# Cross attention in pairs of units: values as the stationary operand, the scaled probabilities of two units as the moving one

## The chip, the cores and the metric

One Trainium2 chip, eight cores, one launch. The metric is the device time of the slowest core in microseconds (us), as the median over runs. Two cores share one batch entry and do the same work on it until the last matrix product of the program, in which each computes half of the output columns; no core writes to another.

## The reference, cut to what matters

The program is two perceiver layers of three sublayers each on x (4 x 64 x 1024) and a context (4 x 1024 x 1024). The change touches only the cross attention of the second layer:

```python
x = x + _L1_xattn_ref(_layernorm(x), ctx, Wq, Wk, Wv, Wo)

def _L1_xattn_ref(latents, context, Wq, Wk, Wv, Wo):
    hidden_states = concatenate([context, latents], axis=1)      # 1024 + 64 keys
    q = (latents @ Wq).reshape(b, 64, 4, 8, 128)                 # 32 heads of 128, 4 key/value heads
    k = (hidden_states @ Wk).reshape(b, 1088, 4, 128)
    v = (hidden_states @ Wv).reshape(b, 1088, 4, 128)
    scores = einsum('bqhgd,bkhd->bhgqk', q, k) / sqrt(128)
    attn = softmax(scores)
    out = einsum('bhgqk,bkhd->bqhgd', attn, v)
    return out.reshape(b, 64, 4096) @ Wo
```

Queries, keys, values and probabilities are each kept as a bf16 high part and a bf16 low part (the remainder), and a product is the sum of three: high by high, high by low, low by high (the table PAIRS).

## The kernel before, in words

Every engine has its own written-out list of instructions; semaphores join them. The order below is that of the code, and there is no scheduler.

**Weights.** SP loads a stream of chunks of 1 MB into a ring of 9 slots (`ring`). The chunks come in the order in which TensorE uses them, and SP loads into a slot once TensorE has released it (`w_used`, counted up by the last matmul on each chunk, L184 in `natural_chunk`). Around the change the stream holds 16 chunks of Wq, 16 of Wo (`wox`), then 40 for the next sublayer (k1, v1, q1, wd1).

**The attention loop.** 32 heads of 64 queries are handled as 16 units (`UNITS`) of two heads, so that a unit has 128 rows of probabilities over 1088 keys. Four units share a key/value head. Per unit n:

- TensorE turns the probabilities `probx` (f32, rows are queries) into key-major form with 9 transposes against the identity (L811), in three groups q: 4, 4 and one of 64 keys (banks 5, 6, 7).
- ScalarE casts each group to its bf16 high part `pTx[0]` (L1154); VectorE subtracts it from the group and leaves the low part `pTx[1]` (L1438).
- TensorE meanwhile computes the scores of unit n + 2 (L743, 6 matmuls of 512 columns) and the output chunk of unit n - 2 (L184, 8 matmuls on one chunk of Wo), then waits for the low parts (`px_lo`) and issues 27 value products (L821): stationary is the turned probability block, moving are 128 columns of values. The result has queries as rows.
- VectorE takes the maximum of the scores of n + 2 (L1412), combines it with that of the latent keys (L1417), adds the two halves of the row sum (L1440), takes the reciprocal (L1442), and scales the product of the unit by it (L1448) into `orow`.
- TensorE turns `orow` (L792, `turn_out`, between the transposes of the next unit), and ScalarE copies the result to `ox` (L1131), the operand of the output chunk.
- ScalarE computes the exponentials of unit n + 1 (L1124, L1126) after its casts of unit n.

What stands ahead of the loop: VectorE's last operations are the low part of the last queries (L1380), the maximum of unit 1 (L1412, L1417) and the maxima of the last eight latent blocks (L1407, from scores that TensorE computes at L752 and ScalarE copies at L1108). TensorE's first transposes wait for `ex_done`, the exponentials of unit 0.

GpSimd works through scale tables of the last sublayer meanwhile (L588 to L592, groups of 288 columns), which are used some 150 us later.

What stands behind the loop: output chunks 14 and 15, the residual (L1330), a layer norm, and the chunks of the next sublayer.

Of the kernel before, what the change touches and what calls it, by code (L numbers as in the profile page):

```python
# [19 lines left out]
F32 = mybir.dt.float32  # L20
# [3 lines left out]
ALU = mybir.AluOpType  # L24
# [4 lines left out]
P = 128  # L29
# [14 lines left out]
KTX = NKX // P + 1  # L44
# [63 lines left out]
def build(nc, a, y_d):  # L108
    with ExitStack() as ctx:
# [227 lines left out]
        def kv_vector(n):  # L337
# [39 lines left out]
        qx = [c3(HX * S).rearrange("p (h t) -> p h t", h=HX) for _ in range(2)]  # L377
        qrow3 = [c3(HALF, F32) for _ in range(2)]
# [10 lines left out]
        pTx = [ca3(KTX * P).rearrange("p (t c) -> p t c", t=KTX) for _ in range(2)]  # L389
        orow = [ca3(P, F32) for _ in range(2)]  # L390
# [8 lines left out]
         px_lo, pv_done, o_ready, ot_done, ox_done) = sems(  # L399
            "xl_done qrow_done trq_done qx_hi qx_lo latkv_done latv_hi latv_lo krow_ready trk_done latk_hi "  # L400
            "latk_lo lat_done lat_kept lat_max sx_done mx_step den_step nmax_ready ex_done px_done px_hi "
            "px_lo pv_done o_ready ot_done ox_done")
# [4 lines left out]
        pv_block, out_block = bank(7)[:, 256:384], bank(7)[:, 128:256]  # L407
# [187 lines left out]
        def _(_m):  # L595
# [192 lines left out]
            def turn_out(n):  # L788
                M.wait_ge(o_ready, n + 1)
                if n >= 1:  # L790
                    M.wait_ge(ox_done, n)
                M.transpose(out_block, orow[n % 2], ident[:]).then_inc(ot_done, 1)  # L792

            def output_chunk(c):
                landed(M, FIRST["wox"] + c)
                M.wait_ge(ox_done, c + 1)
# [6 lines left out]
            for n in range(UNITS):  # L803
                M.wait_ge(ex_done, n + 1)
                for q in range(3):
                    if q == 2 and n >= 1:
                        turn_out(n - 1)
                    for kk in range(1 if q == 2 else 4):
                        kt = 4 * q + kk
                        keys = slice(kt * P, min((kt + 1) * P, NKX))  # L810
                        ins = M.transpose(key_block(q)[:, kk * P:(kk + 1) * P], probx[n % 2][:, keys], ident[:])  # L811
                    ins.then_inc(px_done, 1)
                if n + 2 < UNITS:
                    scores(n + 2)
                if n >= 2:
                    output_chunk(n - 2)
                M.wait_ge(px_lo, 3 * n + 3)
                for kt in range(KTX):
                    rows = 64 if kt == KTX - 1 else P
                    for pi, (a_, w) in enumerate(PAIRS):  # L820
                        ins = M.matmul(pv_block, pTx[a_][0:rows, kt, :], vx[w][0:rows, kt, (n // 4) * P:(n // 4 + 1) * P],  # L821
                                       start=(kt == 0 and pi == 0), stop=(kt == KTX - 1 and pi == 2),
                                       skip_group_check=True)
                ins.then_inc(pv_done, 1)
            turn_out(UNITS - 1)
            output_chunk(UNITS - 2)
            output_chunk(UNITS - 1)


# [189 lines left out]
        def _(_a):  # L1019
# [109 lines left out]
            def out_columns(n):  # L1129
                A.wait_ge(ot_done, n + 1)  # L1130
                A.copy(ox[:, 2 * n:2 * n + 2, :], out_block.rearrange("p (h t) -> p h t", h=2)).then_inc(ox_done, 1)  # L1131
# [15 lines left out]
            for n in range(UNITS):  # L1147
                for q in range(3):
                    A.wait_ge(px_done, 3 * n + q + 1)
                    k = 1 if q == 2 else 4  # L1150
                    rows = 64 if q == 2 else P
                    if q == 2 and n >= 1:
                        out_columns(n - 1)
                    A.copy(pTx[0][0:rows, 4 * q:4 * q + k, :], key_block(q).rearrange("p (k c) -> p k c", k=k)  # L1154
                           ).then_inc(px_hi, 1)
                if n + 1 < UNITS:
                    exponent(n + 1)
            out_columns(UNITS - 1)


# [48 lines left out]
        def _(_v):  # L1209
# [221 lines left out]
            V.wait_ge(lat_max, 2)  # L1431
            for n in range(UNITS):
                s = n % 2
                for q in range(3):
                    V.wait_ge(px_hi, 3 * n + q + 1)
                    k = 1 if q == 2 else 4
                    rows = 64 if q == 2 else P
                    V.tensor_tensor(pTx[1][0:rows, 4 * q:4 * q + k, :], key_block(q).rearrange("p (k c) -> p k c", k=k),  # L1438
                                    pTx[0][0:rows, 4 * q:4 * q + k, :], ALU.subtract).then_inc(px_lo, 1)
                V.tensor_tensor(den[:, s:s + 1], esum[:, s, 0:1], esum[:, s, 1:2], ALU.add).then_inc(den_step, 1)  # L1440
                V.wait_ge(den_step, 2 * n + 1)
                V.reciprocal(rden[:, s:s + 1], den[:, s:s + 1]).then_inc(den_step, 1)  # L1442
# [3 lines left out]
                V.wait_ge(den_step, 2 * n + 2)  # L1446
                V.wait_ge(pv_done, n + 1)
                V.tensor_scalar(orow[s], pv_block, rden[:, s:s + 1], None, ALU.mult).then_inc(o_ready, 1)  # L1448
# [225 lines left out]
```

## Time and profile before

| | us |
|---|---|
| median of 3 runs | 503.78 |
| lowest and highest of them | 502.92, 507.86 |
| the profiled execution, whole | 505.32 |
| its span on the slowest core (core 4) | 503.5 |
| spans of the other cores | 494.8 to 501.3 |

The span is that from the first to the last instruction of a core; the device time of the same execution is 1.8 us longer. The trace has one row for a group of equal instructions: start in us from the start of the span, duration of the group in us, engine, line, operation, output and inputs, count, and in brackets the idle time ahead of it and what ended it. PE is TensorE's matmuls, PEld its weight loads, DVE VectorE, ACT ScalarE, POOL GpSimd. A matmul's duration contains the way through the array; the pitch from one start to the next is what it occupies.

### The profile page before, as it was taken

What the parts mean: (1) busy time and instruction counts of PE and PEld (TensorE: products, weight loads), DVE (VectorE), ACT (ScalarE), POOL (GpSimd) and SP (SyncE); (2) the same over time, 40 slices, a digit from 0 to 9 for tenths busy, and PEclk for the clock granted to TensorE, in tenths of its full rate; (3) what the DMA queues carried; (4) which work ended last, traced back from release to release, by engine and by line L of the source; (5) the groups of instructions that cost most, each with busy time, mean ns of one, the idle gap of its engine ahead of it and who ended that gap; (6) DMA issues with size and microseconds to landing.
All of it is one profiled execution on the core that took longest, in us unless ns stands there. A gap on an engine that the chain in (4) does not pass through costs nothing.

```text
span 503.5 us, 7033 instructions; the slowest of 8 cores (494.8 to 503.5 us)
## 1 busy us (share of the span) xinstructions
PE 450.7 (90%) x2935; PEld 217.0 (43%) x2957; DVE 275.8 (55%) x455; ACT 128.6 (26%) x253; POOL 64.2 (13%) x80
## 2 busy tenths in 40 slices
PE   2598999999999899999999969998867869989997
PEld 1364845737444244555666633333322224222263
DVE  2478463585440534855555430127752986989862
ACT  3375123303021134644444420221101010010000
POOL 0000000000026868880000000000000000000000
PEclk9889999999999899999999998999999987999999
DMA  8999999246189999975555578999999920000000
GB/s 197 321 331 267 341 341 339 111 162 257 36 322 311 295 307 336 331 258 169 167 169 171 178 275 246 323 330 339 337 341 348 356 91 1 1 1 0 1 1 10
DMA packets 17858, 109.75 MB, mean 218 GB/s; under 512 B 3459, under 2 KB 3875, under 8 KB 5387
## 3 DMA queue, kind: packets, MB, share of 16 engines
q1 hardware_dynamic: 17107, 104.82, 62.7%
q0 software_dynamic: 720, 4.49, 2.9%
q8 instruction: 23, 0.38, 0.3%
q14 instruction: 8, 0.07, 0.0%
HBM read 109.17 MB, written 0.13 MB: 217 GB/s over the span
## 4 chain that ended last, share of the span: by engine, by line
PE 66%; DMA 17%; DVE 13%; ACT 2%; issue 1%; SPq 1%; DVEq 0%
PE ps L184 20%; DMA ring<-in_stream 17%; PE ps L311 8%; PE ps L314 7%; PE ps L978 7%; PE ps L821 5%; PE ps L811 3%; PE ps L743 3%; DVE ring L1511 3%; PE ps L921 2%; PE ps L1009 2%; DVE ring L1325 1%; DVE region_a L1391 1%; DVE region_a L298 1%; PE ps L961 1%
## 5 line engine op out<-in xcount | busy, mean ns | idle before, releaser
L184 PE MATMUL ps<-ring,xT 128*64 128x512 f32 (+1 forms) x480 | 108.2, 596 | 4.0 <-DMA ring<-in_stream 2.9
L1511 DVE TENSOR_TENSOR ring<-region_a,ps 128x918 f32<-128x918 int16 (+1 forms) x48 | 52.0, 1107 | 19.8 <-PE ps L921 18.4
L311 PE MATMUL ps<-region_a 128*128 128x256 bf16 x384 | 47.7, 283 | 16.6 <-DVE region_a L298 14.7
L184 PEld LDWEIGHTS ps<-ring,xT 128*64 128x64 f32 x480 | 33.6, 140 | 62.7 <-issue 52.6
L311 PEld LDWEIGHTS ps<-region_a 128*128 128x128 bf16 x384 | 38.5, 102 | 26.7 <-DVE region_a L298 15.1
L978 PE MATMUL ps<-ring,xT 128*64 128x459 f32 (+1 forms) x192 | 46.8, 583 | 0.0
L314 PE MATMUL ps<-region_a 128*128 128x512 bf16 x184 | 45.6, 394 | 0.9 <-issue 0.7
L184 PE MATMUL ps<-ring,region_b 128*64 128x512 f32 x128 | 31.0, 605 | 8.6 <-DMA ring<-in_stream 8.5
L1154 ACT CAST region_a<-ps 128x512 bf16<-128x512 f32 (+1 forms) x48 | 21.4, 482 | 45.4 <-PE ps L811 45.4
L184 PE MATMUL ps<-ring,region_a 128*64 128x512 f32 x128 | 30.8, 604 | 0.0
L821 PEld LDWEIGHTS ps<-region_b,region_a 128*128 128x128 bf16 (+1 forms) x432 | 24.1, 97 | 14.8 <-issue 9.7
L1438 DVE TENSOR_TENSOR region_a<-ps,region_a 128x512 bf16<-128x512 f32 (+1 forms) x48 | 23.7, 548 | 11.7 <-ACT region_a L1154 11.7
L298 DVE TENSOR_TENSOR region_a<-ring,region_a 128x1024 bf16<-128x1024 f32 x16 | 19.0, 1221 | 19.9 <-ACT region_a L290 19.9
L821 PE MATMUL ps<-region_b,region_a 128*128 128x128 bf16 (+1 forms) x432 | 28.5, 219 | 0.8 <-DVE region_a L1438 0.8
L314 PEld LDWEIGHTS ps<-region_a 128*128 128x128 bf16 x192 | 19.0, 102 | 21.6 <-issue 3.8
L340 DVE TENSOR_TENSOR region_b<-ps,region_b 128x512 bf16<-128x512 f32 x16 | 10.7, 687 | 22.4 <-ACT region_b L335 22.4
L569 POOL DMA_DIRECT2D stage<-in_s_gu x10 | 6.0, 602 | 127.8 <-DVE x L1364 125.4
L335 ACT CAST region_b<-ps 128x512 bf16<-128x512 f32 x16 | 9.1, 590 | 50.8 <-PE ps L311 27.9
L290 ACT CAST region_a<-ring 128x1024 bf16<-128x1024 f32 x16 | 16.1, 1044 | 19.5 <-DMA ring<-in_stream 19.5
L743 PE MATMUL ps<-region_b,region_c 128*128 128x512 bf16 x82 | 20.3, 379 | 0.7
L921 PE MATMUL ps<-region_c,region_a 24*128 24x459 bf16 (+1 forms) x96 | 16.6, 371 | 4.7 <-DVE ring L1511 4.7
L811 PE MATMUL ps<-ident,region_a 128*128 128x128 f32 x144 | 20.8, 279 | 0.0
(202 smaller groups left out, 514.8 us busy)
## 6 DMA issues: line engine op xcount, KB each, us to landing
ring<-in_stream SPq DMA_DIRECT2D x96, 1024.0 KB, 16.0
region_a<-in_qw POOLq DMA_DIRECT2D x1, 2752.0 KB, 15.3
ring<-in_stream SPq DMA_DIRECT2D x4, 512.0 KB, 7.3
stage<-in_s_gu POOLq DMA_DIRECT2D x9, 144.0 KB, 7.2
region_b<-in_qd SPq DMA_DIRECT2D x1, 512.0 KB
x<-in_x SPq DMA_DIRECT2D x1, 256.0 KB, 11.1
region_c<-in_bias SPq DMA_DIRECT2D x1, 256.0 KB
region_b<-in_qd SPq DMA_DIRECT2D x1, 176.0 KB
```

Source lines behind the costliest of these rows:

```text
L184: ins = M.matmul(out[half(h), 0:n], lhs(c * kts + k), w[:, k, h * n:(h + 1) * n], start=(first and k == 0), stop=(last and k == kts - 1), ...
L298: V.tensor_tensor(lo[:, c], slot(g)[:, c], hi[:, c], ALU.subtract).then_inc(split_lo_done, 1)
L311: ins = M.matmul(out[:, hh * 256:(hh + 1) * 256], wkv[w][:, k, head * P:(head + 1) * P], ctxT[a_][:, c % 2, k, :], start=(f and hh == 0), ...
L314: ins = M.matmul(out, ctxT[a_][:, c % 2, k, (r - 2) * P:(r - 1) * P], wkv[w][:, k, 512:1024], start=f, stop=l, skip_group_check=True)
L743: ins = M.matmul(bank(2 * (n % 2) + q), qx[a_][:, 2 * n:2 * n + 2, :].rearrange("p h t -> p (h t)"), kx[w][:, n // 4, q * 512:(q + 1) * 51 ...
L811: ins = M.transpose(key_block(q)[:, kk * P:(kk + 1) * P], probx[n % 2][:, keys], ident[:])
L821: ins = M.matmul(pv_block, pTx[a_][0:rows, kt, :], vx[w][0:rows, kt, (n // 4) * P:(n // 4 + 1) * P], start=(kt == 0 and pi == 0), stop=(kt ...
L921: ins = M.matmul(bank(expand_bank(i) + h)[0:rows, 0:w], lhs, rhs, start=True, stop=True, skip_group_check=True)
L978: ins = M.matmul(gu_bank(m, q)[half(jh), 0:w], xT[:, j, :], w_slot(t)[:, jh, 0:w], start=(j == 0), stop=(j == PACK - 1), skip_group_check= ...
L1154: A.copy(pTx[0][0:rows, 4 * q:4 * q + k, :], key_block(q).rearrange("p (k c) -> p k c", k=k)).then_inc(px_hi, 1)
L1438: V.tensor_tensor(pTx[1][0:rows, 4 * q:4 * q + k, :], key_block(q).rearrange("p (k c) -> p k c", k=k), pTx[0][0:rows, 4 * q:4 * q + k, :], ...
L1511: V.tensor_tensor(w_slot(i)[0:rows, :, 0:w], code, ps[0:rows, expand_bank(i):expand_bank(i) + 2, 0:w], ALU.mult).then_inc(weight_made, 1)
```

## The change

In the loop, units are handled in pairs g (units 2g and 2g + 1).

- The probabilities are scaled before they are turned: VectorE adds the row sums, takes the reciprocal and multiplies the 128 x 1088 f32 block `probx` in place (`scaled_probs(n)`). TensorE's transposes of a unit wait for that (`probs_scaled`) where they waited for the exponentials. `scaled_probs(0)` stands behind the maxima of the latent blocks, `scaled_probs(n + 1)` at the end of VectorE's work on unit n.
- `pTx` is twice as wide (256 columns for each block of keys): an even unit fills the left half, an odd unit the right one.
- The value products are issued in odd units alone: 27 matmuls for a pair, stationary the values (128 x 128), moving the 256 columns of both units. The result has head dimensions as rows, as `ox` wants it, so that `turn_out`, `orow` and the scaling of the product go. ScalarE copies 256 columns to `ox` (`out_columns(g)`), at the end of its work on the odd unit.
- The output chunks 2g - 2 and 2g - 1 are both issued in the even unit 2g, behind the scores; the last two stand behind the loop as before. The third group of transposes of an even unit waits for the copy to `ox`, since both use bank 7.

```diff
-        pTx = [ca3(KTX * P).rearrange("p (t c) -> p t c", t=KTX) for _ in range(2)]
-        orow = [ca3(P, F32) for _ in range(2)]
+        pTx = [r.rearrange("p (t c) -> p t c", t=KTX) for r in (ca3(KTX * 2 * P), Carve(region_c, at_qrow3 * 2)(KTX * 2 * P))]
...
             for n in range(UNITS):
-                M.wait_ge(ex_done, n + 1)
+                M.wait_ge(probs_scaled, n + 1)
                 for q in range(3):
-                    if q == 2 and n >= 1:
-                        turn_out(n - 1)
+                    if q == 2 and n >= 2 and n % 2 == 0:
+                        M.wait_ge(ox_done, n // 2)
...
                 if n + 2 < UNITS:
                     scores(n + 2)
-                if n >= 2:
-                    output_chunk(n - 2)
+                if n % 2 == 0:
+                    if n >= 2:
+                        output_chunk(n - 2)
+                        output_chunk(n - 1)
+                    continue
                 M.wait_ge(px_lo, 3 * n + 3)
...
-                        ins = M.matmul(pv_block, pTx[a_][0:rows, kt, :], vx[w][0:rows, kt, (n // 4) * P:(n // 4 + 1) * P],
+                        ins = M.matmul(pv_block, vx[w][0:rows, kt, (n // 4) * P:(n // 4 + 1) * P], pTx[a_][0:rows, kt, :],
...
-            turn_out(UNITS - 1)
-            output_chunk(UNITS - 2)
-            output_chunk(UNITS - 1)
+            for c in range(UNITS - 2, UNITS):
+                output_chunk(c)
...
-            def out_columns(n):
-                A.wait_ge(ot_done, n + 1)
-                A.copy(ox[:, 2 * n:2 * n + 2, :], out_block.rearrange("p (h t) -> p h t", h=2)).then_inc(ox_done, 1)
+            def out_columns(g):
+                A.wait_ge(pv_done, g + 1)
+                A.copy(ox[:, 4 * g:4 * g + 4, :], pv_block.rearrange("p (h t) -> p h t", h=4)).then_inc(ox_done, 1)
...
                 if n + 1 < UNITS:
                     exponent(n + 1)
-            out_columns(UNITS - 1)
+                if n % 2:
+                    out_columns(n // 2)
...
             V.wait_ge(lat_max, 2)
+            def scaled_probs(n):
+                s = n % 2
+                V.wait_ge(ex_done, n + 1)
+                V.tensor_tensor(den[:, s:s + 1], esum[:, s, 0:1], esum[:, s, 1:2], ALU.add).then_inc(den_step, 1)
+                V.wait_ge(den_step, 2 * n + 1)
+                V.reciprocal(rden[:, s:s + 1], den[:, s:s + 1]).then_inc(den_step, 1)
+                V.wait_ge(den_step, 2 * n + 2)
+                V.tensor_scalar(probx[s], probx[s], rden[:, s:s + 1], None, ALU.mult).then_inc(probs_scaled, 1)
+
+            scaled_probs(0)
             for n in range(UNITS):
...
-                V.wait_ge(den_step, 2 * n + 2)
-                V.wait_ge(pv_done, n + 1)
-                V.tensor_scalar(orow[s], pv_block, rden[:, s:s + 1], None, ALU.mult).then_inc(o_ready, 1)
+                if n + 1 < UNITS:
+                    scaled_probs(n + 1)
```

VectorE at the entry of the loop and in its unit 0, before (L1407 is the maxima of the latent blocks, L1438 the low parts, L1412 and L1417 the maximum of unit 2, L1448 the scaling of the product):

```order
122 L1407 TENSOR_REDUCE st<-region_c 128x8
123 L1438 TENSOR_TENSOR region_a<-ps,region_a 128x512 x2
124 L1438 TENSOR_TENSOR region_a<-ps,region_a 64x128
125 L1440 TENSOR_TENSOR st<-st 128x1
126 L1442 RECIPROCAL st<-st 128x1
127 L1412 TENSOR_REDUCE st<-ps 128x1
128 L1417 TENSOR_SCALAR st<-st 128x1
129 L1448 TENSOR_SCALAR region_a<-ps,st 128x128
```

The same place of VectorE now (L1402 is the maxima of the latent blocks, L1443 the low parts, L1407 and L1412 the maximum of unit 2, L1434 the scaling of the probabilities):

```order
122 L1402 TENSOR_REDUCE st<-region_c 128x8
123 L1430 TENSOR_TENSOR st<-st 128x1
124 L1432 RECIPROCAL st<-st 128x1
125 L1434 TENSOR_SCALAR region_a<-region_a,st 128x1088
126 L1443 TENSOR_TENSOR region_c<-ps,region_a 128x4x128 x2
127 L1443 TENSOR_TENSOR region_c<-ps,region_a 64x128
128 L1407 TENSOR_REDUCE st<-ps 128x1
129 L1412 TENSOR_SCALAR st<-st 128x1
130 L1430 TENSOR_TENSOR st<-st 128x1
131 L1432 RECIPROCAL st<-st 128x1
132 L1434 TENSOR_SCALAR region_a<-region_a,st 128x1088
```

Sum, reciprocal and scaling of unit 0 now stand ahead of all low parts, and those of unit 1 behind the maximum of unit 2.

TensorE in units 2 and 3, before (L811 and L792 are transposes, L743 scores, L184 an output chunk, of which one row is 4 matmuls for each half, L821 value products):

```order
L811 MATMUL ps<-ident,region_a 128x128 x8
L792 MATMUL ps<-ident,region_a 128x128
L811 MATMUL ps<-ident,region_a 64x128
L743 MATMUL ps<-region_b,region_c 128x512 x6
L184 MATMUL ps<-ring,region_a 64x512 x4
L821 MATMUL ps<-region_b,region_a 128x128 x27
```

Units 2 and 3 of TensorE now (L805 are the transposes, L818 the value products; the three rows of products ahead of the last stand for nine such pairs of rows):

```order
L805 MATMUL ps<-ident,region_a 128x128 x8
L805 MATMUL ps<-ident,region_a 64x128
L743 MATMUL ps<-region_b,region_c 128x512 x6
L184 MATMUL ps<-ring,region_a 64x512 x8
L805 MATMUL ps<-ident,region_a 128x128 x8
L805 MATMUL ps<-ident,region_a 64x128
L743 MATMUL ps<-region_b,region_c 128x512 x6
L818 MATMUL ps<-region_a,region_b 128x256 x2
L818 MATMUL ps<-region_c,region_b 128x256
```

The output chunk that stood between the scores and the products of an odd unit has moved to the even unit.

## Rows read from the trace of the kernel before

**Rows 1.** The page, part 4: the chain that ended last, by engine.
```profile
PE 66%; DMA 17%; DVE 13%; ACT 2%; issue 1%; SPq 1%; DVEq 0%
```

**Rows 2.** Stretches: us, busy time of PE, PEld, DVE, ACT, POOL; clock, DMA share, GB/s.
```profile
200.60:294.00 93.40, 91.41 (x786) 55.93 (x795) 53.37 (x127) 44.09 (x124) 22.47 (x30) 1.00 0.65 210
...
302.00:403.00 101.00, 86.27 (x422) 30.39 (x424) 43.98 (x93) 15.03 (x30) 0.00 (x0) 0.98 0.98 328
```

**Rows 3.** The chain of waits in order of time, in the loop: start, us, what.
```profile
230.97 1.87 PE ps L184 x8
232.83 1.72 PE ps L821 x27
...
237.09 1.87 PE ps L184 x8
...
288.34 1.02 PE ps L811 x8
...
291.44 1.73 PE ps L821 x27
294.01 3.61 PE ps L184 x16
```

**Rows 4.** The timeline of one unit in the middle of the loop.
```profile
234.48 0.86 PEld L811 LDWEIGHTS ps<-ident,region_a 128*128 128x128 f32 x8
...
235.17 1.07 ACT L1154 CAST region_a<-ps 128x512 bf16<-128x512 f32 x2 [3.30 <-PE ps L811]
...
235.79 1.48 DVE L1438 TENSOR_TENSOR region_a<-ps,region_a 128x512 bf16<-128x512 f32 x3 [0.78 <-ACT region_a L1154]
...
237.19 0.14 DVE L1440 TENSOR_TENSOR st<-st 128x1 f32<-128x1 f32 x1
237.45 1.21 DVE L1412 TENSOR_REDUCE st<-ps 128x1 f32<-128x1024 f32 x1
...
237.79 0.20 ACT L1126 ACTIVATION_READ_ACCUMULATOR region_a<-region_c,st 128x1 f32 x1
...
238.69 0.21 DVE L1417 TENSOR_SCALAR st<-st 128x1 f32<-128x1 f32 x1
```

**Rows 5.** The timeline of the entry of the loop and units 0 and 1.
```profile
200.65 1.18 PE L811 MATMUL ps<-ident,region_a 128*128 128x128 f32 x9
...
201.47 0.69 DVE L1407 TENSOR_REDUCE st<-region_c 128x8 f32<-128x512 f32 x1
...
203.07 0.73 POOL L589 TENSOR_TENSOR stage<-stage,region_c 128x288 f32<-128x288 f32 x1
203.59 0.22 DVE L1440 TENSOR_TENSOR st<-st 128x1 f32<-128x1 f32 x1
...
205.44 1.09 PE L811 MATMUL ps<-ident,region_a 128*128 128x128 f32 x8
...
208.28 1.78 PE L821 MATMUL ps<-region_b,region_a 128*128 128x128 bf16 x27 [0.24 <-DVE region_a L1438]
```

**Rows 6.** Groups by line and shape: busy us, mean ns of one.
```profile
L1236 DVE TENSOR_SCALAR ring<-ring,st 128x2048 f32<-128x2048 f32 x4 | 5.1, 1286 | 0.1
...
L1230 DVE TENSOR_SCALAR ln<-ln,st 128x512 f32<-128x512 f32 x1 | 0.5, 486 | 0.0
...
L241 ACT COPY xT<-ps 128x256 f32<-128x256 f32 x6 | 2.2, 373 | 11.8 <-PE ps L229 11.8
```

**Rows 7.** The chain of waits early in the program, matmuls of 256 columns.
```profile
31.13 1.31 PE ps L311 x12
```

**Rows 8.** Stretches around an idle TensorE, core 4, columns as in rows 2.
```profile
170.00:172.00 2.00, 0.00 (x1) 0.03 (x1) 1.85 (x1) 0.00 (x0) 2.00 (x1) 1.00 1.07 363
172.00:175.70 3.70, 3.70 (x12) 1.06 (x12) 0.00 (x0) 0.59 (x1) 3.18 (x5) 0.54 0.97 299
...
301.90:305.10 3.20, 2.77 (x8) 1.04 (x10) 0.33 (x1) 0.05 (x1) 0.00 (x0) 0.50 0.87 275
```

**Rows 9.** The same after the same gap on core 0.
```profile
167.00:171.00 4.00, 4.00 (x26) 1.80 (x28) 1.42 (x3) 2.03 (x4) 3.48 (x5) 1.00 0.92 273
```

More of the change, by code:

```diff
@@ L377, in build @@
         qx = [c3(HX * S).rearrange("p (h t) -> p h t", h=HX) for _ in range(2)]
+        at_qrow3 = c3.at
         qrow3 = [c3(HALF, F32) for _ in range(2)]
@@ L398, in build @@
          latk_lo, lat_done, lat_kept, lat_max, sx_done, mx_step, den_step, nmax_ready, ex_done, px_done, px_hi,
-         px_lo, pv_done, o_ready, ot_done, ox_done) = sems(
+         px_lo, pv_done, probs_scaled, ox_done) = sems(
             "xl_done qrow_done trq_done qx_hi qx_lo latkv_done latv_hi latv_lo krow_ready trk_done latk_hi "
             "latk_lo lat_done lat_kept lat_max sx_done mx_step den_step nmax_ready ex_done px_done px_hi "
-            "px_lo pv_done o_ready ot_done ox_done")
+            "px_lo pv_done probs_scaled ox_done")
         def key_block(q):
             return bank(5 + q)[0:(64 if q == 2 else P), 0:(1 if q == 2 else 4) * P]
-        pv_block, out_block = bank(7)[:, 256:384], bank(7)[:, 128:256]
+        pv_block = bank(7)[:, 256:512]
         c4 = Carve(region_b)
@@ L786, in _ @@
             latents(1)
[L788 to L792, printed above, removed]
             def output_chunk(c):
                 landed(M, FIRST["wox"] + c)
-                M.wait_ge(ox_done, c + 1)
+                M.wait_ge(ox_done, c // 2 + 1)
                 if c == 0:
@@ L1151, in _ @@
                     rows = 64 if q == 2 else P
[L1152 to L1155, printed above, removed]
+                    A.copy(pTx[0][0:rows, 4 * q:4 * q + k, n % 2 * P:(n % 2 + 1) * P],
+                           key_block(q).rearrange("p (k c) -> p k c", k=k)).then_inc(px_hi, 1)
                 if n + 1 < UNITS:
                     exponent(n + 1)
-            out_columns(UNITS - 1)
+                if n % 2:
+                    out_columns(n // 2)
             ln_root(4)
@@ L1431, in _ @@
             V.wait_ge(lat_max, 2)
+            def scaled_probs(n):
[7 more added lines that the diff above has]
+            scaled_probs(0)
             for n in range(UNITS):
-                s = n % 2
                 for q in range(3):
@@ L1437, in _ @@
                     rows = 64 if q == 2 else P
[L1438 to L1442, printed above, removed]
+                    hi, lo = (t[0:rows, 4 * q:4 * q + k, n % 2 * P:(n % 2 + 1) * P] for t in pTx)
+                    V.tensor_tensor(lo, key_block(q).rearrange("p (k c) -> p k c", k=k), hi, ALU.subtract).then_inc(px_lo, 1)
                 if n + 2 < UNITS:
```

## The prediction

> **What bounds the kernel now.** I read the chain that ended last by engine first: TensorE is two thirds of it, DMA 17% [rows 1]. The stretches then say where each holds [rows 2]. In the attention loop (200.6 to 294) TensorE is busy 91.4 of 93.4 us and DMA only 0.65. Behind it (302 to 403) DMA is at 0.98 and 328 GB/s. It cannot start earlier: the ring is full when the loop ends, and each slot comes free when TensorE releases a chunk. So what the loop loses or gains shifts all that follows, one for one, and I compare the time at which output chunk 14 starts (294.01, rows 3).
>
> Inside the loop I read the chain in order of time [rows 3]. From 230.97 to 237.09 is one unit, 6.12 us, all TensorE: output chunk 1.87, value products 1.72, and 2.54 for ten transposes and six score matmuls. A transpose occupies 0.107 (0.86 for eight) [rows 4]. Nothing waits, so in the middle of the loop TensorE's own work is the bound. The timeline of a unit [rows 4], counted from its first transpose T = 234.48, shows what lies beneath: the casts start at T+0.69, the low parts at T+1.31, and the last of these ends at T+2.79. In unit 1, which has no output chunk, the products start at 208.28, 2.84 behind the unit's start at 205.44, and there TensorE does wait [rows 5]. That row is the model for every odd unit of the changed kernel.
>
> **The change, part by part.** All in us of TensorE's time, against the profiled execution.
>
> *Middle of the loop (units 2 to 13).* Even unit: transposes and scores without `turn_out` 2.54 - 0.11 = 2.43, two output chunks 3.74, together 6.17. Odd unit: the transposes and scores end at 2.43 too, but the low parts are there only at 2.84: a wait of 0.41 that an output chunk used to hide. Then 27 products of 256 columns. No such product is in the loop, but twelve bf16 matmuls of 256 columns, each with new weights, took 1.31 [rows 7], 0.109 each, so 2.95, against 2 x 1.72 before. Odd unit 5.79, pair 11.96 against 12.24: 0.28 saved, six times 1.7.
>
> *Does VectorE keep up?* It now has the scaling of 128 x 1088 f32 in each unit. Of two scalings in place by a column, 2048 elements take 1.286 and 512 take 0.486 [rows 6]: 0.52 ns an element, hence 0.79 for 1088. Its work in a unit: low parts done, the maximum (1.21) may start at T+2.71, ends T+3.92, the small step L1417 to T+4.16, sum and reciprocal 0.35 (0.26 from L1440 to L1412 in rows 4, and three hand-overs of 0.03), scaling to T+5.3, TensorE at T+5.4. The exponentials end at T+3.4 (the accumulator read at 237.79 is their last) and are not late. 5.4 is under 5.79 and 6.17, so in the middle it is covered, by 0.4 in an odd unit. If the scaling ran at half that rate (1.3), the odd unit would be 5.9.
>
> *Entry.* Here nothing covers it. Before, TensorE began to turn unit 0 at 200.65, the exponentials having been ready for long [rows 5]. Now the first scaling stands on VectorE behind the latent maxima, which run at 201.47 to 202.16. Sum and reciprocal to 202.5, scaling to 203.3, TensorE at 203.4: 2.8 lost.
>
> *Unit 0.* It has transposes and scores only, and then waits for the scaling of unit 1 behind the maximum of unit 2: 5.4, against 4.79 before (200.65 to 205.44): 0.6 lost, with 3.0 of idle.
>
> *Unit 1.* 5.79, against 1.72 + 2.84 = 4.56: 1.2 lost.
>
> *Units 14 and 15.* Unit 14: without scores, with two chunks, 0.96 + 3.74 + 0.15 = 4.85 against 4.83: nothing (without a maximum to take, VectorE is ready by then). Unit 15: no scores, no chunk, 5.79 against 4.83 (288.34 to 293.17) [rows 3]: 1.0 lost.
>
> *Exit.* Before 0.84 from the last product (293.17) to the output chunk (294.01): scaling, transpose, copy. Now one copy of 256 columns, 0.37 [rows 6], and about 0.23 around it: 0.2 saved.
>
> *New waits.* ScalarE waits for the products of the pair ahead of its copy; queued behind are the casts of the next even unit, which start 0.69 into it anyway, while the copy ends at about 0.55. TensorE's third group of transposes waits for the same copy and comes at 0.86. Neither costs. The output chunks release their slots in twos; DMA at 0.65 has room for it, nothing. No DMA is moved; SP's order is as before.
>
> Sum of these: 2.8 + 0.6 + 1.2 - 1.7 + 0 + 1.0 - 0.2 = 3.7 lost.
>
> *VectorE beside GpSimd.* GpSimd is at work until about 226, so beside the entry and units 0 to 3. The sum L1440, 0.14 long in the middle [rows 4], took 0.22 and ended at 203.81, with GpSimd's L589 (ended 203.80): it waited for it [rows 5]. The scaling is a far larger reader of the same memory. Bounds: 0, and for the entry and unit 0, where it is on the path, a wait for one GpSimd operation each; with 0.73 for the one shown, 1.5 in all. Some more may come in units 1 and 3. I take 1.0, in the upper half, since GpSimd is busy most of that time.
>
> The Trainium skill, page "SBUF — State Buffer", section "SBUF: two separate sides", has a rule that speaks against the change here: a VectorE operation that uses both of its ports and a GpSimd operation take the shared pair exclusively, and the loser waits for the whole of the other. L1440 beside L589 agrees; that a GpSimd operation with one input would hold the scaling too is shown by no row. By the rule each wait would be half an operation on average, some 0.4, and GpSimd's tables would come later, which nobody waits for.
>
> *The clock.* The change puts two idle stretches of some 3 us into TensorE's time, ahead of unit 0 and of unit 1. No matmul runs from 170 to 172 [rows 8], and then the granted clock was at 0.54 from 172 to 175.7, that is mostly the lower level of 1.2 GHz, and full again after. The same after the layer norm behind the loop (0.50 from 301.9). On core 0 the like stretch of 2.2 us was followed by a full clock [rows 9]; at this place the clock fell on five of eight cores, and behind the loop, after over 3 us, on all eight. So a fall is likely after each of the two. It lasts some 3.3 to 3.7 us, in which TensorE's work takes twice as long. In unit 0 that is at most 2.1 (the scores come later, and with them the maximum and the scaling), in unit 1 at most 1.8, and least if most of the stretch falls in idle time. Bounds 0 and 3.9; I take half, 1.9.
>
> Total: 3.7 + 1.0 + 1.9 = 6.6 slower. 505.32 + 6.6 = 511.9 for the profiled execution, which itself stood 1.5 above the median of the runs. From the median of 503.78 it is **510.4 us**.
>
> **The rivals.**
> - *A, the structure alone costs.* The clock holds, or falls where TensorE waits anyhow, and GpSimd hardly disturbs: 3.7 and a little, about 508.0. For it: the clock held on three cores after 2.2 us; in unit 0 more than half the time is idle and can take slow clock for nothing. Against it: the gaps are longer than 2.2.
> - *B, faster.* TensorE's work alone decides, because the low parts come sooner than I think when no `turn_out` and no copy stands between them, and the entry is hidden. A pair then needs 6.17 + 2.43 + 2.95 = 11.55, that is 0.69 less, over eight pairs 5.5 saved: 498.3. It decides if the low parts end by T+2.4 and the scaling of unit 0 before 200.6. Against it: in rows 4 the low parts run without a gap from the first cast on (1.48 for three), and VectorE's order puts the first scaling behind 202.16.
> - *C, the scaling runs at one element per cycle.* 1.3 in place of 0.79: 0.5 each at the entry and in unit 0, and 0.1 in seven odd units, 1.7 on top of 6.6, and with it more idle time: 512.3. Rows 6 speak against it, but those ran with GpSimd idle.
> - *D, the change doesn't halve the cost of the products.* If 27 wide products occupy as much as 54 narrow ones (3.44 for a pair), each odd unit is 0.49 longer, eight times 3.9: 514.3. Rows 7 speak against it; the moving tiles lie in two regions here.
>
> **How the numbers follow.** Forecast 0.55, A 0.22, B 0.05, C 0.13, D 0.05. A measurement of this kernel can tell about 1% (5.0 us) from no change. Faster by over 1%: B, 0.05. Within 1%, up to 508.8: most of A, 0.18, and the part of the forecast with little clock loss, 0.11, together 0.29. Slower: the rest, 0.66. The range reaches from 505.0, below A's by half of its entry cost, to 514.0, which holds C and leaves out D and B.
>
> **What the changed profile would show.** Right: the first transposes of the loop wait for VectorE, some 2.8 to 3.8 later behind the last latent scores than before; unit 0 about 5.4 or more; in the middle a pair of 11.96, with a wait of 0.4 for the low parts ahead of the products of each odd unit and none in the even; 27 products in 2.95; a scaling of 0.79 once GpSimd is done and longer before; output chunk 14 starting about 6 us later behind the entry; a clock near 0.5 for some 3 us in units 0 and 1; and the DMA stretch behind the loop as long as before. Wrong: a scaling near 1.3, a pair over 12.2 or near 11.5, a full clock in units 0 and 1 (then A), or a DMA stretch that became shorter and gave part of it back.

## The result, and the profile after

The changed kernel takes 512.11 us (median of 4, 511.79 to 520.6) against 503.77 (median of 4): a ratio of 1.015, with a 95% interval of 1.0109 to 1.0191. It is slower.

The experiments were timed in four groups, on other chips, where the kernel before stood at 502.8, 508.8, 505.1 and 510.7. In some executions of every kernel, and in most of the second and fourth group, a whole die has a lower clock behind the loop and the time is some per cent longer. So a ratio stands only beside its interval, and the verdicts go first by the traces, in which the middle of the loop repeats from core to core to 0.1 us (in experiment 4 to 0.5).

The profiled execution took 511.89; its slowest core is core 7. Page, parts 1 and 4:

```profile
PE 449.7 (88%) x2725; PEld 212.9 (42%) x2725; DVE 283.7 (56%) x455; ACT 129.2 (25%) x245; POOL 66.2 (13%) x80
...
PE 62%; DMA 20%; DVE 12%; ACT 3%; SPq 2%; issue 1%; DVEq 0%
```

Two hundred matmuls fewer (2725 against 2935), and hardly less busy time of TensorE, whose share of the chain fell from 66% [rows 1]. The chain of waits of core 7, in order of time, answers to rows 3: entry, units 0 and 1, one pair of the middle, and the end of the loop.

```profile
196.03 0.89 PE ps L752 x24
196.95 0.59 ACT region_c L1104
197.56 0.70 DVE st L1402
198.68 0.80 DVE region_a L1434
199.61 2.15 PE ps L805 x9
201.76 2.57 PE ps L743 x6
204.36 1.24 DVE st L1407
206.13 0.80 DVE region_a L1434
206.97 2.18 PE ps L805 x9
209.15 2.56 PE ps L743 x6
211.71 3.51 PE ps L818 x27
215.22 1.13 PE ps L805 x9
...
251.26 1.13 PE ps L805 x9
252.39 1.29 PE ps L743 x6
253.69 3.58 PE ps L184 x16
257.27 0.60 PE ps L805 x4
257.90 0.59 ACT region_a L1148
258.51 1.49 DVE region_c L1443 x3
260.05 3.22 PE ps L818 x27
263.27 1.13 PE ps L805 x9
...
294.80 3.24 PE ps L818 x27
298.57 3.67 PE ps L184 x16
```

The reader is to see three things. Ahead of 199.61 and again ahead of 206.97 the chain runs through ScalarE and VectorE: the latent maxima (L1402), the maximum (L1407) and the scaling (L1434), while TensorE stands still. The same nine transposes (L805) take 2.15 and 2.18 in units 0 and 1 and 1.13 later, the same six scores 2.57 and 2.56 against 1.29: TensorE at half its clock. And in the middle a pair is 12.01 (251.26 to 263.27), against 12.24.

The stretches of the same core give the clock: wait at the entry, unit 0, unit 1, units 2 to 13 (columns as in rows 2).

```profile
196.92:199.61 2.69, 0.00 (x1) 0.03 (x1) 2.27 (x6) 0.59 (x1) 2.27 (x3) 0.86 0.98 359
199.61:206.97 7.36, 4.71 (x15) 2.60 (x16) 4.03 (x8) 2.76 (x7) 5.51 (x7) 0.50 0.99 324
206.97:215.15 8.18, 8.18 (x42) 5.51 (x43) 4.21 (x8) 2.77 (x7) 7.01 (x10) 0.66 0.90 303
215.15:287.23 72.08, 69.98 (x440) 39.44 (x439) 46.47 (x96) 34.10 (x90) 10.65 (x13) 1.00 0.52 173
...
307.40:408.00 100.60, 86.15 (x420) 30.46 (x420) 43.59 (x92) 15.04 (x30) 0.00 (x0) 0.98 0.97 328
```

Unit 0 ran at 0.50 throughout, that is at 1.2 GHz, unit 1 at 0.66 on average. The DMA stretch behind the loop runs at the same 328 GB/s as before [rows 2]. Those two windows have bounds set by hand; between two events that every core has, the first and the last L184 on the chunks of the next sublayer, it takes 104.5 to 108.0 over the cores before (median 106.3) and 105.7 to 107.3 now (106.2). Nothing is given back there.

To compare cores and kernels I take from each core's trace the time from the end of the last chunk of queries (the last L184 ahead of the loop) to the start of output chunk 14, cut at the first transposes of units 0, 1, 2, 14 and 15. All in us; a range is over the eight cores.

| | to unit 0 | unit 0 | unit 1 | units 2 to 13 | unit 14 | unit 15 and exit | sum |
|---|---|---|---|---|---|---|---|
| before | 3.47 | 4.79 | 4.56 | 73.44 | 4.83 | 5.67 | 96.8 |
| after | 6.33 to 6.47 | 6.63 to 7.36 | 6.88 to 8.18 | 72.08 | 4.72 | 6.63 | 103.5 to 105.3 |

The median core loses 7.0 in this stretch (103.72 against 96.76). Core 7, the slowest of the execution, loses 8.5, and so does core 3, which is one of the fastest (span 504.0). The median time rose by 8.3, and the interval of the ratio, 5.5 to 9.6 us, takes in 7.0 as well as 8.5.

### The profile page after: what moved, and what is told of

Its sections match the earlier page's. It is cut to its first block, busy times and chain, and to the rows that moved or that the text cites. A ratio compares the mean times of both kernels' runs of the same rounds, so it can differ in the third digit from the quotient of the medians.

```text
span 510.1 us, 6537 instructions; the slowest of 8 cores (502.6 to 510.1 us)
## 1 busy us (share of the span) xinstructions
PE 449.7 (88%) x2725; PEld 212.9 (42%) x2725; DVE 283.7 (56%) x455; ACT 129.2 (25%) x245; POOL 66.2 (13%) x80
## 4 chain that ended last, share of the span: by engine, by line
PE 62%; DMA 20%; DVE 12%; ACT 3%; SPq 2%; issue 1%; DVEq 0%
PE ps L184 22%; DMA ring<-in_stream 20%; PE ps L974 7%; PE ps L311 6%; PE ps L314 5%; PE ps L818 5%; PE ps L805 3%; DVE ring L1511 3%; PE ps L743 3%; DVE region_c L1443 2%; PE ps L917 2%; PE ps L1005 2%; DVE ring L1320 1%; DVE region_a L1386 1%; PE ps L957 1%
## 5 line engine op out<-in xcount | busy, mean ns | idle before, releaser
L184 PE MATMUL ps<-ring,xT 128*64 128x512 f32 (+1 forms) x480 | 110.0, 605 | 6.6 <-ACT xT L241 4.2
L184 PEld LDWEIGHTS ps<-ring,xT 128*64 128x64 f32 x480 | 33.7, 141 | 67.6 <-issue 54.7
L311 PE MATMUL ps<-region_a 128*128 128x256 bf16 x384 | 45.9, 277 | 12.5 <-DVE region_a L298 12.5
L311 PEld LDWEIGHTS ps<-region_a 128*128 128x128 bf16 x384 | 37.5, 100 | 21.6 <-DVE region_a L298 13.0
L184 PE MATMUL ps<-ring,region_b 128*64 128x512 f32 x128 | 31.0, 605 | 12.1 <-DMA ring<-in_stream 12.1
L1443 DVE TENSOR_TENSOR region_c<-ps,region_a 128x512 bf16<-128x512 f32 (+1 forms) x48 | 23.8, 548 | 31.8 <-ACT region_a L1148 31.7
L184 PE MATMUL ps<-ring,region_a 128*64 128x512 f32 x128 | 29.2, 598 | 0.6 <-ACT region_a L1127 0.6
L818 PE MATMUL ps<-region_a,region_b 128*128 128x256 bf16 x144 | 25.1, 277 | 3.7 <-DVE region_c L1443 3.7
L1148 ACT CAST region_a<-ps 128x512 bf16<-128x512 f32 (+1 forms) x48 | 19.8, 481 | 31.8 <-PE ps L805 31.8
L314 PEld LDWEIGHTS ps<-region_a 128*128 128x128 bf16 x192 | 18.5, 99 | 20.4 <-issue 1.9
L743 PE MATMUL ps<-region_b,region_c 128*128 128x512 bf16 x96 | 25.9, 411 | 0.0
L805 PE MATMUL ps<-ident,region_a 128*128 128x128 f32 x144 | 21.2, 297 | 5.4 <-DVE region_a L1434 5.4
L805 PEld LDWEIGHTS ps<-ident,region_a 128*128 128x128 f32 x144 | 16.5, 147 | 13.5 <-DVE region_a L1434 9.2
L1407 DVE TENSOR_REDUCE st<-ps 128x1 f32<-128x1024 f32 x16 | 19.4, 1210 | 2.5 <-PE ps L743 2.5
```

The lines of the kernel that those rows point to most:

```text
L184: ins = M.matmul(out[half(h), 0:n], lhs(c * kts + k), w[:, k, h * n:(h + 1) * n], start=(first and k == 0), stop=(last and k == kts - 1), ...
L311: ins = M.matmul(out[:, hh * 256:(hh + 1) * 256], wkv[w][:, k, head * P:(head + 1) * P], ctxT[a_][:, c % 2, k, :], start=(f and hh == 0), ...
L314: ins = M.matmul(out, ctxT[a_][:, c % 2, k, (r - 2) * P:(r - 1) * P], wkv[w][:, k, 512:1024], start=f, stop=l, skip_group_check=True)
L743: ins = M.matmul(bank(2 * (n % 2) + q), qx[a_][:, 2 * n:2 * n + 2, :].rearrange("p h t -> p (h t)"), kx[w][:, n // 4, q * 512:(q + 1) * 51 ...
L818: ins = M.matmul(pv_block, vx[w][0:rows, kt, (n // 4) * P:(n // 4 + 1) * P], pTx[a_][0:rows, kt, :], start=(kt == 0 and pi == 0), stop=(kt ...
L1148: A.copy(pTx[0][0:rows, 4 * q:4 * q + k, n % 2 * P:(n % 2 + 1) * P], key_block(q).rearrange("p (k c) -> p k c", k=k)).then_inc(px_hi, 1)
```

## The experiments

All are made from the changed kernel.

**1. The first scaling early.**

```diff
             queries_lo(2)
+            scaled_probs(0)
             tables_kept(9)
             queries_lo(3)
             top(1)
             negated(1)
             latents_top(1)
             V.wait_ge(lat_max, 2)
-            scaled_probs(0)
```

> The changed kernel with the scaling of unit 0's probabilities moved up on VectorE, from behind the latent maxima to behind the low part of the third block of queries, where VectorE waits. Theory (the loss is at the entry and in units 0 and 1: the order on VectorE, the missing cover, and the lower clock behind the idle time): the first transposes follow the last latent scores at once (2.7 us won), unit 0 takes about 5.6 in place of 6.6 to 7.4 since no idle stretch lies ahead of it, unit 1 still 7.0; 3.9 in all, about 508.2 against 512.1. Rival 1 (GpSimd at the same memory stretches VectorE's work in units 0 and 1): only the 2.7 of the entry, 509.4. Rival 2 (what is won at the entry is waited for later, by DMA or ScalarE): 511 to 512.

506.33 us, ratio to the kernel before 1.0074 (1.0047 to 1.0101), where the changed kernel has 1.015. The time to unit 0 is 3.47 on every core, as before the change: 2.9 won, and not waited for later. Unit 0 takes 5.5 to 6.1, unit 1 still 6.8 to 7.2, sum 99.5 to 100.1, on the median core 3.8 less where 3.9 was expected. Rival 2 falls, and rival 1 as the whole account, since more than the entry was won; but the part of it on GpSimd is real. On core 1 the clock was at 1.00 all through unit 0, and yet it took 6.06; VectorE and GpSimd there:

```profile
196.29 0.69 DVE L1402 TENSOR_REDUCE st<-region_c 128x8 f32<-128x512 f32 x1
...
197.01 1.48 DVE L1443 TENSOR_TENSOR region_c<-ps,region_a 128x512 bf16<-128x512 f32 x3
...
199.65 0.73 POOL L591 TENSOR_TENSOR stage<-stage,region_c 128x288 f32<-128x288 f32 x1
...
199.78 0.61 DVE L1423 TENSOR_TENSOR st<-st 128x1 f32<-128x1 f32 x1
```

The sum (L1423 in this kernel) ends at 200.39, as GpSimd's L591 does at 200.38, 0.46 later than with its usual 0.15: the wait for GpSimd is real, and this is its size. Five of the eight cores have it here in unit 0 (sums of 0.61 to 0.65), a sixth has a scaling of 1.19 in its place. Another 0.18 is VectorE's own: the maxima of the latent blocks (L1402) now end at 196.98, ahead of the low parts, which start 1.54 into the unit where in experiment 2 they start 1.36 into it. That gives 5.54 on the core without a wait for GpSimd.

**2. The idle time filled.** Added work whose result nothing reads; nothing is left out.

```diff
+            def spare_products(k, out):
+                for _ in range(k):
+                    M.matmul(out, kx[0][:, 0, 0:P], kx[0][:, 0, 0:256], start=True, stop=True,
+                             skip_group_check=True)
+
+            spare_products(24, pv_block)
             for n in range(UNITS):
...
                     scores(n + 2)
+                if n == 0:
+                    M.wait_ge(lat_kept, 2)
+                    spare_products(26, bank(4)[:, 0:256])
```

> The changed kernel with 24 matmuls of 256 bf16 columns ahead of the loop and 26 behind the scores of unit 0, whose result nothing reads, so that TensorE is not idle in the two waits of some 2.7 and 3 us. Theory (idle time lowers the clock, and that costs about 3 us in units 0 and 1): granted clock 1.00 there, entry 2.7 as before, unit 0 5.4 and unit 1 6.0; 2.5 to 3 us faster than the changed kernel, about 509.4. Rival (units 0 and 1 are long by VectorE's chain and GpSimd, the clock falls but nothing waits on it): no gain, 512, or slower by the added matmuls.

507.58 us, ratio 1.0100 (1.0072 to 1.0128). Fifty matmuls more, and faster than the changed kernel. The stretches of core 1: wait, unit 0, unit 1.

```profile
193.80:196.40 2.60, 2.60 (x25) 2.09 (x23) 2.27 (x6) 0.59 (x1) 2.40 (x3) 1.00 1.00 347
196.40:201.75 5.35, 5.32 (x41) 4.05 (x42) 3.84 (x8) 2.66 (x7) 4.08 (x6) 1.00 1.01 335
201.75:207.75 6.00, 5.65 (x42) 3.99 (x43) 3.84 (x8) 2.66 (x7) 5.30 (x7) 1.00 0.94 337
```

Clock 1.00; unit 0 is 5.36 to 5.66 over the cores, unit 1 5.99 to 6.01, the way to unit 0 6.2 to 6.6. The sum is 101.0 to 101.6: against 103.7, what the lower clock costs the median core is 2.6, and core 7 lost 4.2 by it. The rival falls. The ratios alone would not show it, since their intervals overlap (1.0109 to 1.0191 for the changed kernel). What is left over the kernel before, 4.4, is structure.

**3. The products of the first pair apart.**

```diff
                         output_chunk(n - 1)
+                    else:
+                        products(0, True)
                     continue
...
+                products(n, n < 2)
```

(`products(n, apart)` is the changed kernel's loop of 27 products, on the 128 columns of unit n alone where apart.)

> The changed kernel with the value products of the first pair apart: 27 of 128 columns in unit 0, in its wait for VectorE, and 27 in unit 1. Theory: unit 0 remains bound by VectorE's chain (5.4 and the lower clock), unit 1 takes 4.6 in place of 7.1, since 27 narrow products (1.7) stand there in place of 27 wide ones (3.2) and no long idle stretch lies ahead of it: about 2.4 faster, 509.7. Rival (the products of unit 0 delay the chain, since transposes and products stand at the lower clock): unit 0 longer by up to 1.7, gain under 1.

508.34 us, ratio 1.0106 (1.0074 to 1.0138). Unit 0 6.6 to 7.6, unit 1 5.3 to 5.5, sum 101.9 to 103.1: 1.4 won on the median core where I expected 2.4. Neither is right as it stood: unit 0 is 0.3 longer, as the rival has it though by less, and unit 1 is 1.8 shorter and not 2.5. I had left out that unit 1 has VectorE's chain as well: the transposes of unit 2 wait for a scaling that follows the maximum of unit 3, and that makes 5.3 a floor for any unit, not for unit 0 alone. The floor is within 0.05 of unit 0's in the run before (5.36).

**4. One output chunk in each unit.**

```diff
-                if n % 2 == 0:
-                    if n >= 2:
-                        output_chunk(n - 2)
-                        output_chunk(n - 1)
+                if n >= 2:
+                    output_chunk(n - 2)
+                if n % 2 == 0:
                     continue
```

> The changed kernel with one output chunk in each unit from 2 on, in place of two in each even one. Theory (a unit can't be shorter than VectorE's chain of low parts, maximum, sum, reciprocal and scaling, 5.4): even unit 5.4 in place of 6.0, odd unit 2.4 + 1.9 + 3.2 = 7.4 in place of 6.0; 0.8 more for a pair, six times: about 5 slower, 517. Rival (TensorE's own work decides, so that covering the wait for the low parts in odd units gains): a pair of 11.6 in place of 12.0, 2.4 faster, 509.7.

520.77 us (six runs, 514.09 to 525.58), ratio 1.0281 (1.0225 to 1.0337); expected was 517, and the three fastest of the six took 514.1 to 518.2. By the trace units 2 to 13 take 76.6 to 77.1 in place of 72.08: 0.8 more for each of six pairs, as expected. One even unit and the start of the next, chain of waits:

```profile
240.09 0.60 PE ps L805 x4
240.69 0.02 issue
240.72 0.59 ACT region_a L1147
241.31 0.02 issue
241.33 1.48 DVE region_c L1442 x3
242.81 1.14 DVE st L1406
...
244.49 0.80 DVE region_a L1433
245.29 0.04 issue
245.34 1.21 PE ps L805 x9
```

The even unit is 5.25 (240.09 to 245.34), none of it TensorE's after the first 0.6: casts, low parts, maximum, scaling. That is the floor in the open. It is why both chunks must stand in the even unit as long as the maximum comes ahead of the scaling. The rival falls.

**5. The scaling ahead of the maximum**, on top of experiment 1.

```diff
-                if n + 2 < UNITS:
-                    top(n + 2)
-                    negated(n + 2)
                 if n + 1 < UNITS:
                     scaled_probs(n + 1)
+                if n + 2 < UNITS:
+                    top(n + 2)
+                    negated(n + 2)
```

> The first scaling early, as in the run before, and in each unit the sum, reciprocal and scaling of the next unit ahead of the maximum of the one after it on VectorE. Theory (the chain of low parts, maximum and scaling bounds units 0 and 1 alone): unit 0 4.9 in place of about 6, unit 1 6.0 to 7 since its idle stretch is 2.5 and the clock may still fall, units 2 to 15 as before; 1.5 faster than with the first scaling early alone, ratio to the kernel before 1.004. Rival (the scaling then waits for ScalarE's exponentials, and what comes behind it, the maximum, is late for ScalarE): no gain, 1.007.

> The same kernel as the run with the scaling ahead of the maximum, timed again. Its trace shows 97.6 to 99.3 us on that stretch, 0.9 to 2.6 over the kernel before, the difference between cores being the clock in unit 1. Theory: ratio 1.003 to 1.005. Rival: 1.007, as with the first scaling early alone.

The first timing (511.66 us, the kernel before at 508.75 and up to 563) decides nothing: its ratio of 0.9896 is contradicted by its own trace, in which the stretch is 0.9 to 2.6 longer than in the kernel before. The second gives 1.0036 (1.0008 to 1.0064). Unit 0 is 4.7 to 5.4, so the floor moved down to 4.7. Unit 1 is 6.00 on two cores and 7.15 or 7.16 on the other six, in both profiled executions: with 2.3 to 2.9 of idle ahead of it the clock held or fell, and a fall costs 1.16. Sum 97.6 to 99.4.

**6. The pairs undone**, on top of experiment 1: values stationary as in the changed kernel, narrow products in each unit, a chunk in each.

```diff
-                if n % 2 == 0:
-                    if n >= 2:
-                        output_chunk(n - 2)
-                        output_chunk(n - 1)
-                    continue
-                products(n, False)
+                if n >= 2:
+                    output_chunk(n - 2)
+                products(n, True)
```

> The first scaling early; values stationary as in the changed kernel, but 27 products of 128 columns in every unit and one output chunk in each unit from 2 on, as the kernel before has it. Theory (wide products and two chunks in a row give nothing in the middle, since the wait for the low parts of the odd unit and the bubbles take up what they save): unit 0 5.6 and unit 1 5.4 by VectorE's chain, at a full clock since TensorE is not idle for long, units 2 to 13 6.02 each against 6.01 for half a pair, units 14 and 15 4.7 each in place of 10.7 for both; together 93.0 us from the last latent scores to output chunk 14, against 93.1 in the kernel before and 96.4 with the first scaling early: ratio 1.000. Rival (wide products are what carries the middle): units of 6.1 or more, ratio over 1.004.

> The same kernel as the run with pairs undone, timed again for the same reason. Its trace shows 96.5 to 97.4 us from the last chunk of queries to output chunk 14, against 96.8. Theory: ratio to the kernel before 1.000 to 1.001. Rival (narrow products cost more than the trace shows): over 1.004.

The first timing had 504.37 us beside the same 508.75, a ratio of 0.9893 (0.9859 to 0.9926) that its trace does not bear out either; the second had 511.3 and a ratio of 1.0014 (0.9994 to 1.0034). Units 2 to 13 take 72.14, against 72.08 in pairs: the pairs as the change has them save 0.06 in twelve units. What the middle gained, 1.4, comes from `turn_out`, which the stationary values make needless: twelve of them at 0.107 are 1.3, and the narrow products without it are 1.3 under the kernel before. Unit 0 5.5 to 6.2, unit 1 5.3 to 5.9, exit 5.34, sum 96.5 to 97.5, the kernel before's 96.8.

**7. Units 0 and 1 filled**, on top of 6, with the scaling ahead of the maximum.

```diff
-            latents(1)
...
+                if n == 0:
+                    M.wait_ge(qx_lo, 4)
                 if n + 2 < UNITS:
                     scores(n + 2)
+                if n == 0:
+                    M.wait_ge(lat_kept, 1)
+                    latents(1)
```

(ScalarE's copy of these scores follows its exponentials in unit 0, and VectorE takes their maxima at the end of unit 2.)

> As the run with pairs undone, and the scaling ahead of the maximum, and the last eight latent scores of TensorE behind the scores of unit 2 in unit 0, where it would wait, with the copy and the maxima of them later on ScalarE and VectorE. Theory: 0.8 off the way to unit 0, unit 0 5.05, unit 1 4.7, the rest as there: about 1.9 faster than the kernel before, ratio 0.996. Rival (the latent maxima in unit 2 are late for VectorE, or units 0 and 1 are bound by something else): ratio 0.999 to 1.001.

> The same kernel as the run with pairs undone and units 0 and 1 filled, timed again. Its trace shows 94.4 us on the same stretch, 2.4 less than the kernel before. Theory: ratio 0.995, between the kernel before and the run with a half chunk. Rival: as before within 0.2%.

First 506.93 us, ratio 0.9967 (0.989 to 1.0043), then 502.37, ratio 0.9929 (0.9902 to 0.9956). To unit 0 2.49, unit 0 4.8 to 5.2, unit 1 4.7 to 5.2, sum 94.2 to 94.7: 2.3 under the kernel before. The second interval takes in the 0.995 that was expected.

**8. Pairs with half a chunk**, on top of 7: units 2 to 13 in pairs again, with one and a half chunks in the even unit.

```diff
+                apart = n < 2 or n >= UNITS - 2
                 if n >= 2:
-                    output_chunk(n - 2)
-                products(n, True)
+                    if n >= UNITS - 2:
+                        output_chunk(n - 2)
+                    elif n % 2 == 0:
+                        output_chunk(n - 2)
+                        output_chunk(n - 1, (0,))
+                    else:
+                        output_chunk(n - 2, (1,))
+                if n % 2 or apart:
+                    products(n, apart)
```

> As the run with pairs undone and units 0 and 1 filled, but units 2 to 13 in pairs with wide products, and of the two output chunks of a pair one and a half in the even unit and the last half in the odd one, where it covers the wait for the low parts. Units 0, 1, 14 and 15 have narrow products. Theory: even unit 2.43 + 2.8 = 5.24, over VectorE's chain of 4.7; odd unit 2.43 + 0.94 + 3.16 = 6.53; a pair of 11.77 in place of 12.02, six times 0.25 = 1.5 faster than with pairs undone and filled: about 3.4 faster than the kernel before, ratio 0.993. Rival (the even unit meets VectorE's or ScalarE's chain): ratio 0.996.

> The same kernel as the run with pairs and a half chunk, timed again, since the times of that call scatter by over 1% for every kernel in it. Its trace shows 92.6 us from the last chunk of queries to output chunk 14, against 96.8 in the kernel before on every core. Theory (what the loop saves goes one for one to the end): 4.1 faster than the kernel before, ratio 0.992. Rival (the DMA stretch behind the loop gives part of it back): 0.995 or more.

First 505.74 us beside a kernel before at 508.75, with no ratio to be had, then 500.74, ratio 0.9914 (0.9893 to 0.9935): faster than both the kernel before and the changed one. A pair of the middle, chain of waits of the second timing's profile:

```profile
227.06 3.16 PE ps L799 x27
230.22 1.13 PE ps L815 x9
...
231.41 1.24 PE ps L744 x5
232.65 2.73 PE ps L184 x12
235.38 1.13 PE ps L815 x9
236.51 1.29 PE ps L744 x6
237.80 1.01 PE ps L184 x4
```

All of it is TensorE's. Units 2 to 13 take 70.48 on most cores, 1.65 less than with narrow products and 2.96 less than before the change; sum 92.5 to 93.1. So wide products do pay, once the wait of the odd unit is covered; the traces show that, while the intervals of the ratios with narrow and with wide products overlap. On the median core the stretch is 3.9 us under the kernel before (3.7 to 4.2 over the cores), and the medians of the times differ by 4.4, with an interval of 3.3 to 5.4. The rival of the second timing, that the DMA stretch gives part of it back (0.995 or more), falls.

## Why the prediction was right, and where its terms were not

The forecast was 510.4, slower; measured 512.11, within the range. Each term of the sum, beside what the runs gave:

| term | forecast | measured | from |
|---|---|---|---|
| entry | +2.8 | +2.9 | 6.33 against 3.47 |
| unit 0 | +0.6 | +0.6 | 5.36 against 4.79, full clock (experiment 2) |
| unit 1 | +1.2 | +1.4 | 6.00 against 4.56, full clock (experiment 2) |
| units 2 to 13 | -1.7 | -1.4 | 72.08 against 73.44 |
| unit 14 | 0 | -0.1 | 4.72 against 4.83 |
| unit 15 and exit | +0.8 | +1.0 | 6.63 against 5.67 |
| GpSimd | +1.0 | about 0 to 0.2, once 0.6 | below |
| clock | +1.9 | +2.6, on core 7 +4.2 | experiment 2 |

- *The entry* is shown: experiment 1 takes it away and changes nothing else up to unit 0.
- *Unit 0 and the chain.* The price of the scaling was right to 0.01 where GpSimd leaves it alone (0.79, read off two other shapes), and so rival C falls. That the chain is covered in the middle held, by 0.6, but only because both chunks stand in the even unit (experiment 4), which the prediction does not say. One of its readings is off by 0.1, and nothing hangs on it: the last accumulator read of the exponentials (237.79, 0.20 long) ends at T+3.5, not T+3.4.
- *The products.* A mis-sized term: 27 products with 256 columns occupy 3.16, not 2.95. Their pitch of 0.109 was right; what the row of twelve [rows 7] could not show is what stands around the three products of 64 keys:

```profile
214.52 0.27 PE L818 MATMUL ps<-region_c,region_b 128*128 128x256 bf16 x1
214.72 0.39 PE L818 MATMUL ps<-region_a,region_b 64*128 64x256 bf16 x2
214.95 0.27 PE L818 MATMUL ps<-region_c,region_b 64*128 64x256 bf16 x1
215.15 0.94 PEld L805 LDWEIGHTS ps<-ident,region_a 128*128 128x128 f32 x9 [0.21 <-issue]
```

  From 214.52 to 214.72 and from 214.95 to 215.15 the pitch is 0.20 in place of 0.109, some 0.1 lost each time. The narrow products have the same two gaps: in the trace of the kernel before they start 0.056 apart, with 0.15 ahead of the three of 64 keys and 0.15 behind them. The 1.72 that the prediction took for them has the gaps in it, and the 2.95 that it built from a pitch has not.

  Even units were 6.01, not 6.17, which gave back most of it. Rival D falls, since 3.16 is still under 3.44, though 0.21 of its 0.49 is there.
- *GpSimd.* The mechanism is there, in the size of 0.4 to 0.6, but in the changed kernel it met the path seldom: at the entry 7 of 8 cores had no wait, in unit 0 one of 8 had 0.6. That is partly the moment at which the operations meet, since in experiment 1 six of eight cores had 0.4 to 0.6 in unit 0. No run leaves GpSimd's work out. The scaling, for which I had charged most of the 1.0, mostly did not wait. Here it is in unit 2 of core 7:

```profile
219.18 1.51 POOL L590 TENSOR_SCALAR region_c<-stage,st 128x288 bf16<-128x288 f32 x1
...
219.62 0.79 DVE L1434 TENSOR_SCALAR region_a<-region_a,st 128x1088 f32<-128x1088 f32 x1
```

  GpSimd's operation had begun first and was the one to take longer, 1.51 in place of 1.00. In unit 2 of core 6 it is the other way round:

```profile
218.56 0.73 POOL L589 TENSOR_TENSOR stage<-stage,region_c 128x288 f32<-128x288 f32 x1
...
218.76 1.11 DVE L1434 TENSOR_SCALAR region_a<-region_a,st 128x1088 f32<-128x1088 f32 x1
```

  Here GpSimd's operation of two inputs kept its 0.73 and the scaling took 0.32 longer. The Trainium skill ("SBUF — State Buffer", "SBUF: two separate sides") lets whoever starts first keep the ports for its whole instruction; the rows of core 6 agree, the rows of core 7 do not, as far as the spans of GpSimd can be trusted. Why the two differ is open. This term was the one that was wrong by most.
- *The clock* was mis-sized the other way: I took half of the bounds, and it was 0.7 above that on the median core. The falls came on all eight cores. On six the clock came back during unit 0 and fell again around the start of unit 1; on cores 3 and 7 it stayed at 0.50 from the entry through unit 0 and into unit 1. That a fall is caused by the idle time, and that it costs, is shown by experiment 2. The price of one fall is seen singly in experiment 5: 1.16.
- *Rival A* (508.0) needed a clock that holds; it did on no core. *Rival B* (498.3) failed on its conditions: the entry was not hidden, the low parts came at 2.84. But its sum has something: a pair of 11.75 is what experiment 8 reaches, by covering that wait.
- *That the loss passes to the end one for one* held as far as the traces can tell: from output chunk 14 to the end the cores take 207.3 to 211.6 before (median 210.5) and 208.6 to 211.5 now (209.8). The nearness of 8.5 (core 7) and 8.3 (the medians of the times) is no proof of it. The spans of the two profiled executions' slowest cores differ by 6.6, since core 4 entered the loop 3.9 later before than core 7 does now, and needed 2.0 less behind it.

The mis-sizings nearly cancel: GpSimd was 1.0 too much, the structure (4.4 in place of 3.7) and the clock 0.7 too little each, so that on the median core the forecast of 6.6 met 7.0. That closeness is in part luck. What the 8.3 has over 7.0 lies within the interval of the ratio. It may be that the slowest core is one on which the clock fell for longest, the maximum of eight draws, which I had not asked for; core 3, with the same loss as core 7 and a span of 504.0, shows that the clock of these two units alone does not decide it. Why the clock stays low for longer on some cores is open; the runs show that it does (unit 1 between 6.88 and 8.18), not why.

## What to carry to other kernels

Where a loop is bound by one engine, count a change not by that engine's work alone but as the larger of its work and the longest chain through the others in each iteration, and do the first and the last iterations by themselves, since there the cover is missing: here the middle gained 1.4 and the ends lost 8.4 on the median core. A new step on a chain belongs as early in its engine's order as its inputs allow, and its first instance ahead of the loop, not behind whatever stood there last. And idle time of TensorE has a second price, the lower clock of the work behind it, so a stage that must wait is worth filling with its neighbour's work.

## What the runs showed of the hardware that was not expected

- Fifty matmuls for nothing made the kernel faster by 2.6 us in the loop, by keeping the clock at 2.4 GHz.
- After 2.3 to 2.9 us of idle the clock held on two cores of eight and fell on six, in each of two profiles (experiment 5); after the 2.7 to 3.2 of the changed kernel it was low in unit 0 and in unit 1 on all eight. With idle stretches of at most 1.4 (experiment 6) it held on all eight.
- GpSimd took longer beside the in place scaling on VectorE even where GpSimd's operation had begun first (1.51 in place of 1.00), while VectorE's small sum of two SBUF operands ended with GpSimd's (0.61 in place of 0.15), and the scaling itself took 1.11 beside a GpSimd operation of two inputs.
- A run of bf16 products loses 0.1 us where the contraction goes from 128 rows to 64 and 0.1 where it goes back, with 128 columns moving as with 256.
